# Moving the feature and group work of a graph attention kernel between its mask steps

### What is the reference?

```
h  = (x @ weight.T).reshape(n, 4, 32)
C  = alpha_src[None] + alpha_dst[:, None]           # per head, from h
tau = adj.T[..., None] * exp(max(0.2 * C, C))
att = tau / tau.sum(axis=1)
z   = einsum('mnh,nhf->mhf', adj.T[..., None] * att, h)
out = layernorm(x + z.reshape(n, 128) + bias)
```

### Which lines change?

Three steps of the start move into the loop at fixed tiles: on ScalarE the copies of pieces 2 and 3 and the exponentials of groups 2 and 3, on VectorE the products and subtractions of pieces 2 and 3 (tiles 8 to 15) and the terms and weights of groups 2 and 3. The weights of a group are cut in two steps (w and v, the denominators), and the wait for them stands in front of the product. The comparisons of the last head of tiles 6 and 7 ahead of their turn (f6, f7) become ordinary ones. The last ten tiles have 2 and 3 heads on ScalarE by turns (25) where they had 2,3,3,2,3,2,3,3,2,3 (26). The last four tiles are handled whole on TensorE's side as before.

```diff
--- before.py
+++ after.py
@@ -43,13 +43,14 @@
 
 
 PE_ORDER = "p0 d0 d1 d2 d3 s0 s1 s2 s3 s4 s5 s6 s7 p1 t p2 b p3 p4 p5 p6 p7".split()
-ACT_ORDER = "E p0 d0 d1 d2 d3 c0 p1 c1 p2 e0 p3 c2 p4 e1 h0 p5 h1 p6 p7 c3 q e2 h2 e3 h3".split()
-DVE_ORDER = ("l0 l1 l2 t0 l3 f0 f1 l4 f2 f3 l5 l6 l7 c0 a c1 f4 b t1 f5 g n0 k0 w0 m0 m1 r1 n1 k1 w1 x0 x1 m2 c2 n2 k2 t2 r2 f6 t3 r3 x2 w2 "
-             "c3 n3 k3 m3 w3 x3 f7").split()
+ACT_ORDER = "E p0 d0 d1 d2 d3 c0 p1 c1 p2 e0 p3 c2 p4 e1 h0 p5 h1 p6 p7 c3".split()
+DVE_ORDER = "l0 l1 l2 t0 l3 f0 f1 l4 f2 f3 l5 l6 l7 c0 a c1 f4 b t1 f5 g n0 k0 w0 v0 m0 m1 r1 n1 k1 w1 v1 x0 x1 c2 n2 k2 c3".split()
+ACT_AT = {4: "h2", 5: "q e2", 6: "h3", 17: "e3"}
+DVE_AT = {4: "m2", 5: "x2 t2 r2", 6: "m3", 7: "x3", 8: "w2", 10: "v2", 15: "t3", 17: "r3", 19: "w3", 26: "v3"}
 ROW_HEADS = (3, 2, 1, 0)
-EARLY_ROUNDS = 4
 ACT_HEADS = (3, 2, 3, 2, 3, 3, 2, 3)
 FIRST_HEADS = (2, 2, 1, 2, 2, 2, 2, 2)
+LAST_HEADS = (2, 3) * 5
 
 
 def gat_resnorm(nc, xT, x_own, adj, w_nat_in, w_t_in, att_src, att_dst, bias, out):
@@ -210,6 +211,8 @@
             return next(g for g, (first, end) in enumerate(GROUPS) if first * CHUNK <= jt < end * CHUNK)
 
         def act_heads(i):
+            if i >= NT - len(LAST_HEADS):
+                return LAST_HEADS[i - NT + len(LAST_HEADS)]
             return FIRST_HEADS[i] if i < len(FIRST_HEADS) else ACT_HEADS[i % len(ACT_HEADS)]
 
         def by_scalar(i):
@@ -465,11 +468,16 @@
             def load_table(func):
                 return lambda _: act.preload_act_table(func)
 
-            for what in ACT_ORDER:
+            def step(what):
                 {"E": load_table(ACT.Exp), "p": copy_projected, "d": copy_row,
                  "e": exponentials, "q": own_exponentials, "h": high, "c": compare}[what[0]](int(what[1:] or 0))
+
+            for what in ACT_ORDER:
+                step(what)
             for i in range(EARLY_STEPS, NT):
                 compare(i)
+                for what in ACT_AT.get(i, "").split():
+                    step(what)
                 for n in pieces_at(i - HIGH_LAG):
                     high(n)
 
@@ -545,6 +553,7 @@
 
             def multiply(n):
                 tiles, kind, v = piece(n)
+                dve.wait_ge(wgt_ready, group_of(tiles.start) + 1)
                 dve.tensor_tensor(v, h_of[:, tiles, :, :],
                                   wgt_n[:, kind, tiles, :].rearrange("p t (h o) -> p t h o", o=1)
                                   .to_broadcast([P, PIECE, HEADS, FO]), ALU.mult).then_inc(val_ready, 1)
@@ -570,7 +579,6 @@
             def weights(g):
                 n = (GROUPS[g][1] - GROUPS[g][0]) * CHUNK
                 tiles = slice(GROUPS[g][0] * CHUNK, GROUPS[g][1] * CHUNK)
-                last = by_kind[:, :, :, tiles, :, FO]
                 dve.wait_ge(exps, g + 1)
                 for kind in range(2):
                     op = dve.scalar_tensor_tensor(out=wgt_n[:, kind, tiles, :], in0=wgt[:, kind, tiles, :],
@@ -578,6 +586,10 @@
                                                   in1=inv_size[:, :].rearrange("p (a h) -> p a h", a=1)
                                                   .to_broadcast([P, n, HEADS]), op0=ALU.mult, op1=ALU.mult)
                 op.then_inc(wgt_ready, 1)
+
+            def denominators(g):
+                tiles = slice(GROUPS[g][0] * CHUNK, GROUPS[g][1] * CHUNK)
+                last = by_kind[:, :, :, tiles, :, FO]
                 for kind in range(2):
                     op = dve.tensor_scalar(last[:, 0, kind, :, :], wgt[:, kind, tiles, :], FEATURE_SCALE, None, ALU.mult)
                 op.then_inc(den_done, 1)
@@ -587,7 +599,6 @@
                                                   scalar=FEATURE_SCALE, in1=last[:, 0, kind, :, :],
                                                   op0=ALU.mult, op1=ALU.subtract)
                 op.then_inc(den_done, 1)
-                dve.wait_ge(wgt_ready, g + 1)
 
             def largest(c):
                 dve.wait_ge(x_in[c], 16)
@@ -625,9 +636,12 @@
                                   .to_broadcast([P, DT, HEADS]), ALU.add).then_inc(d_rel_ready, 1)
                 dve.wait_ge(prep, 8)
 
+            def step(what):
+                {"t": terms, "r": relative, "w": weights, "v": denominators, "m": multiply, "x": low, "c": compare, "k": keep_edges, "n": other_edges,
+                 "l": largest, "f": compare_last_head, "a": maxima, "b": maxima_of_all, "g": references}[what[0]](int(what[1:] or 0))
+
             for what in DVE_ORDER:
-                {"t": terms, "r": relative, "w": weights, "m": multiply, "x": low, "c": compare, "k": keep_edges, "n": other_edges,
-                 "l": largest, "f": compare_last_head, "a": maxima, "b": maxima_of_all, "g": references}[what[0]](int(what[1:] or 0))
+                step(what)
 
 
             def attention(k):
@@ -708,11 +722,11 @@
                 op.then_inc(norm_by_vector, 1)
 
             for i in range(EARLY_STEPS, NT):
-                if i > EARLY_ROUNDS:
-                    other_edges(i - 1)
+                other_edges(i - 1)
                 compare(i)
-                if i > EARLY_ROUNDS:
-                    keep_edges(i - 1)
+                keep_edges(i - 1)
+                for what in DVE_AT.get(i, "").split():
+                    step(what)
                 for n in pieces_at(i - LOW_LAG):
                     low(n)
                 for n in pieces_at(i):
```

### Where does the old version spend its time?

The page is one execution under the profiler, slowest core; times in us unless marked ns, Lnnn a source line. Parts: engine busy times, 40 slices in busy tenths (PEclk is TensorE's granted clock), DMA queues, the critical chain, the costliest instruction groups (busy, mean ns, idle before and its releaser), DMA issues.

```text
span 248.8 us, 11672 instructions; the slowest of 8 cores (246.2 to 248.8 us)
## 1 busy us (share of the span) xinstructions
PE 215.8 (87%) x5335; PEld 208.9 (84%) x5335; DVE 222.3 (89%) x363; ACT 203.4 (82%) x226; POOL 48.5 (19%) x93
## 2 busy tenths in 40 slices
PE   0799987766999999999999899999999999978900
PEld 0647987755999999999999899999999999968900
DVE  0679999999999999999999999999999989864880
ACT  2067997099999999999999999999999999980030
POOL 1009601100112111121111132212210000004351
PEclk9999999979799999999999999999999999997975
DMA  5996999984477677876666657766675000000011
GB/s 75 273 337 55 65 83 85 88 125 38 29 53 53 49 49 47 55 53 48 46 48 45 49 44 50 56 49 47 48 46 46 4 5 3 3 3 3 5 46 38
DMA packets 13265, 14.58 MB, mean 59 GB/s; under 512 B 1568, under 2 KB 12192, under 8 KB 13216
## 3 DMA queue, kind: packets, MB, share of 16 engines
q0 software_dynamic: 9216, 8.39, 48.8%
q1 hardware_dynamic: 3712, 5.44, 8.0%
q10 hardware_dynamic: 288, 0.00, 0.1%
HBM read 38.47 MB, written 0.52 MB: 157 GB/s over the span
## 4 chain that ended last, share of the span: by engine, by line
ACT 64%; DVE 15%; issue 8%; PE 6%; DMA 3%; POOL 0%; SPq 0%; POOLq 0%; ACTq 0%; DVEq 0%
ACT masks L431 59%; ACT feat L438 5%; DMA feat<-in_xT 3%; DVE masks L542 2%; PE ps L346 2%; DVE masks L509 2%; DVE x_max L594 2%; PE ps L379 2%; DVE val L548 1%; PE ps L358 1%; DVE feat L555 1%; PE ps L389 1%; DVE stats L696 1%; DVE masks L533 1%; DVE hs L680 1%
## 5 line engine op out<-in xcount | busy, mean ns | idle before, releaser
L379 PE MATMUL ps<-feat,masks 128*128 128x66 f16 x3328 | 185.0, 195 | 9.6 <-issue 4.7
L431 ACT ACTIVATE masks<-d_rows,s_all 128x1024 fp8e4<-128x1024 f32 x162 | 170.1, 1134 | 0.1
L379 PEld LDWEIGHTS ps<-feat,masks 128*128 128x128 fp8e4 x3328 | 151.5, 99 | 10.9 <-issue 5.5
L389 PE MATMUL ps<-feat,adj 128*128 128x99 f16 (+1 forms) x1024 | 135.7, 215 | 2.1 <-issue 2.1
L386 PE MATMUL ps<-feat,masks 128*128 128x66 f16 x768 | 88.0, 196 | 0.0
L542 DVE TENSOR_TENSOR masks<-masks,adj 128x1024 uint32<-128x1024 uint32 x64 | 77.8, 1216 | 5.2 <-ACT masks L431 5.1
L389 PEld LDWEIGHTS ps<-feat,adj 128*128 128x128 fp8e4 x1024 | 66.5, 98 | 2.4 <-issue 2.4
L509 DVE TENSOR_SCALAR masks<-d_rows,s_all 128x1024 fp8e4<-128x1024 f32 x94 | 67.9, 744 | 0.5 <-ACT d_rows L452 0.5
L283 POOL DMA_DIRECT2D adj<-in_adj x64 | 37.9, 598 | 147.9 <-PE ps L389 131.3
L386 PEld LDWEIGHTS ps<-feat,masks 128*128 128x128 fp8e4 x768 | 51.0, 99 | 0.0
L533 DVE SCALAR_TENSOR_TENSOR masks<-masks,adj 128x192 uint32<-128x192 uint32 x64 | 22.3, 348 | 0.1
(11 more groups left out here) (69 smaller groups left out, 48.9 us busy)
## 6 DMA issues: line engine op xcount, KB each, us to landing
adj<-in_adj POOLq DMA_DIRECT2D x64, 128.0 KB, 4.9
feat<-in_xT SPq DMA_DIRECT2D x8, 512.0 KB, 11.2
xb<-in_x_own SPq DMA_DIRECT2D x1, 512.0 KB, 6.5
out_rows<-hs SPq DMA_DIRECT2D x4, 128.0 KB, 1.8
w_nat<-in_w_nat SPq DMA_DIRECT2D x1, 64.0 KB, 2.7
w_ext<-in_w_t SPq DMA_DIRECT2D x1, 64.0 KB, 3.5
bias_rows<-in_bias SPq DMA_DIRECT2D x1, 64.0 KB, 9.1
att<-in_att_src ACTq DMA_DIRECT2D x1, 0.5 KB, 3.3
```

What stands on the lines that cost most here:

```text
L379: pe.matmul(ps[:, t, h * HALF:(h + 1) * HALF], masks[:, slot, h, nodes], feat[:, jt, h, level * HALF:(level + 1) * HALF], start=jt == 0 an ...
L389: mm = pe.matmul(ps[:, t, own * HALF:own * (HALF + V)], adj8[:, jt % ADJ_RING, nodes], by_level[:, jt, level, 1, 0:own, :], start=False, s ...
L431: op = act.activation(masks[:, i % RING, h, :], d_rows[:, h, :], ACT.Relu, bias=s_all[:, i, h:h + 1], saturate=False)
```

### How long did it take before?

| what | us |
|---|---|
| median time | 251.01 |
| the profiled execution | 250.85 |
| its span, slowest core | 248.8 (cores 246.2 to 248.8) |
| TensorE busy | 215.8 |
| VectorE busy | 222.3 |
| ScalarE busy | 203.4 |
| chain of waits: ScalarE | 64% of the span |

### What did the forecast say?

ScalarE was taken as the bound, comparing without a gap until mask 63. 3.3 us of lead plus 1.04 us from the heads summed to 4.3 us, taken as about 4 us: 247.0 us, range 245.4 to 249.6.

### What happened to the run time?

Faster: a run takes 0.82% less time than it did.

The changed kernel takes 249.01 us (median of 4 runs, 248.45 to 249.39) against 250.99 us: the ratio is 0.9918, with an interval of 0.9893 to 0.9942. That is 2.0 us, inside the range and about half of the 4 us that were forecast. The profiled execution took 248.64 us, the span of its slowest core (core 3) 246.9 us. Some executions show cores at a lower granted clock and take some per cent longer; the ratios in this document leave the slowest of these out.

A forecast was written before the change was run, and what follows sets the result against it.

The forecast's parts named there:

- The hole and its refill: ScalarE's start: 5.61 us wait filled by comparing tile 4 from about 40.7 us; new waits about 1.6, 0.4, 1.4 us.
- ScalarE then stands about 3.3 us further ahead: ScalarE at tile 9: its lead after the new waits, counted as 3.3 us of the 4.3 us sum.
- The replay of both engines: ScalarE and VectorE replayed with the profile rows' durations, giving the new waits and the 3.3 us lead at tile 9.
- VectorE's room: VectorE's waits for masks, mostly between 200 and 223 us, can all go; its own bound is about 4.8 us.
- The heads: Last ten tiles on ScalarE: 25 heads instead of 26, another 1.04 us; VectorE gets one comparison of 0.70 us.
- that tail: The end: TensorE still waits for mask 63 and pays its slow clock again, so the gain is mask 63's, about 4 us.
- The way to the other side that was named: Middle tiles: TensorE loses clock, loop terms delay masks 8 to 26, mask 63 no earlier: about 252 us; slower: 0.06.

The follow-up runs named there:

- The two kernels that ran on another chip: Kernel before with late VectorE terms moved later, without and with ScalarE's comparisons of tiles 4 and 5 put earlier: 252.18 and 252.88 us against 252.69.
- VectorE's side alone: Kernel before with group 2's denominators and group 3's weights and denominators later on VectorE, ScalarE's order unchanged: 252.18 us against 252.69, ratio 0.9972.

### Why was the prediction right in direction and twice too large?

**What set the measured time.** ScalarE compares masks almost without a gap up to the last tile, and on the slowest core the closing work can begin only when the last mask is there and multiplied. On ScalarE the change saves 1.7 us from its last copy of projections to its last comparison (185.7 to 184.0 us, on every core). The spans of the eight cores fell by as much in the mean (247.1 to 245.5 us), that of the slowest core by 1.9 us and the time by 2.0. Of the 1.7 us, 1.0 is the one comparison less in the last ten tiles: with the heads changed alone, this stretch of ScalarE's came down by 1.03 us and the time from 251.62 to 250.40 us. Only 0.7 is the new order. It turned the waits of 5.6 and 1.1 us at the start into waits of 3.3 us in all, and gave 2.49 us back as a new wait further on.

**The hole and its refill: right.** The hole is the 5.6 us that ScalarE stood before the feature copy. The forecast was that ScalarE starts the comparisons of tile 4 at once, meets waits of about 1.6, 0.4 and 1.4 us, and is 3.3 us ahead at tile 9. The trace has 1.64, 0.31 and 1.38 us, and the feature copy behind tile 9 (piece 4) starts 22.7 us behind the last copy of projections instead of 26.4: 3.7 us ahead, 0.4 of it exponentials that were only put off.

**The step that failed: "ScalarE then stands about 3.3 us further ahead" was carried to the end unchanged.** The replay of both engines ended at tile 9. At tile 17 the change lets ScalarE wait for the relative terms of the last group, the input of its exponentials, which VectorE makes at its own tile 17; and ScalarE, being ahead, is there first. It stood 2.5 us on every core (2.49 on the slowest), with the comparisons of tile 18 behind it. With those exponentials one tile later the wait was gone, ScalarE was 2.0 us faster, and the kernel took 247.47 us against 251.62 for the one before; with VectorE's terms one tile later the wait was 4.57 us, and the kernel took 251.55 us, no better than before. That is the shown cause of the missing gain: 3.3 and 1.04 us less 2.49 are 1.85 us, where 1.7 came.

The Trainium skill, "PSUM — Partial Sum Buffer", section "Engine vs sequencer instructions", says that the queues of ScalarE and VectorE are strict first-in, first-out. The trace agrees: nothing overtook the waiting exponentials in those 2.49 us.

**VectorE's room: enough in sum, but not where it is needed.** It was put at 4.8 us, by adding its waits. The sum was not too large: with the exponentials one tile later the last mask came 3.7 us earlier than before, and VectorE still waited 1.8 us on its way there. But VectorE has no gap between 50 and 100 us, and most of its slack lies behind 200 us, while ScalarE needs its products early. When ScalarE's comparisons of tiles 4 and 5 were moved into the hole alone, ScalarE stood 3.83 us at the next feature copy, and the time was 251.18 us against 251.62. The change avoids this, as VectorE starts that product 4.3 us earlier. Even with the wait at tile 17 removed, 0.45 us came back at the product for tiles 32 to 39.

**The heads: right.** Forecast 1.04 us on ScalarE, measured 1.03, and VectorE's extra 0.70 us cost nothing.

**TensorE: right in part.** It was forecast to be paced by the masks, to gain nothing by its earlier start and to lose clock again at the last wait. On the slowest core that is so: it waits 0.80, 1.53 and 2.27 us for masks between 215 and 223 us, at a clock of 0.92 and then 0.50. But the forecast took that tail as fixed. From mask 63 to the first closing instruction it was 2.1 to 3.4 us on the eight cores before and 2.1 to 5.3 after. On the core with 5.3 us (core 2) TensorE had run at a clock of 0.81 between 48 and 66 us and of 0.83 between 90 and 100 us, and never waited for mask 63: it had not caught up, and set the end itself. Core 6, at 0.81 in the first of these stretches and at 1.00 in the second, closed after 2.7 us. This did not decide the 2 us, but it has a part in which core is slowest, and it takes part of any further gain.

**The way to the other side that was named: half of it came.** It was that TensorE loses its clock in the middle, that the terms put into the loop delay the masks of tiles 8 to 26, and that mask 63 then comes no earlier (252 us). On the slowest core TensorE's clock was 1.00 from 66 to 215 us. The masks did lose their lead, from 4.3 us at mask 8 to 0.3 us behind the kernel before at mask 26, since VectorE paces them there. But mask 63 still came 1.7 us earlier, as ScalarE needs VectorE only at its products and terms.

### What carries over to other kernels?

When a wait is taken from an engine that runs without a gap to the end, follow that engine to every later place where it needs another, at its new, earlier time; the lead lasts only to the first such place that was not moved too. Add up all its waits rather than look at the longest: with the one comparison less, the sum explained the length of ScalarE's run in six rearranged kernels to 0.4 us. In a pair of engines that are both full, a small step that only prepares later work (here two exponentials of 0.3 us) belongs one round behind its input, not in the same round.

### What did the runs show of the hardware?

TensorE's clock fell after short waits. Before, a single wait of 2.4 us (in the stretch 220 to 225 us, still at 1.00) was followed by 0.66 in the next stretch; after, waits of 0.80, 1.53 and 2.27 us with short work between them gave 0.50 in the stretch 220 to 225 us, which is the lower of its two levels (1.2 of 2.4 GHz), and 0.90 in the next, where it worked without a gap. It had fallen before the third wait: the granted clock is 0.72 from 219.0 to 219.5 us and 0.50 from there. The waits as TensorE's timeline has them:

```profile
217.54 0.43 PE L382 MATMUL ps<-feat,masks 128*128 128x66 f16 x8 [0.80 <-DVE masks L550]
219.62 0.62 PE L382 MATMUL ps<-feat,masks 128*128 128x66 f16 x8 [1.53 <-DVE masks L550]
...
222.73 0.62 PE L382 MATMUL ps<-feat,masks 128*128 128x66 f16 x8 [2.27 <-DVE masks L550]
```

The same eight matmuls take 0.43 us at the higher and 0.62 us at the lower clock. The Trainium skill, "TensorE: Matmul & The Clock Gate", section "What's actually happening", says that the gate that follows how busy the engine has been has just these two settings. The trace of the change agrees: on core 3 each stretch from 219.5 to 226 us is at 0.50 and those from 66 to 215 us are at 1.00, and the values between are stretches with part of each.

The two kernels that ran on another chip show a third value. On six of their eight cores the granted clock was 0.81 in the stretch 90 to 100 us, and on core 0 of the one with VectorE's side alone in every stretch from 80 to 170 us, where TensorE worked without a gap. It did 526 matmuls there between 100 and 120 us, against 571 on core 6 of the kernel before, at 1.00. What set this clock is not shown.

The eight cores also begin the steady part at different times (the last copy of projections starts at 35.6 to 37.3 us after the change). Before and after, the core that began last is the slowest; with the exponentials one tile later it is the one that began first, whose TensorE was late.
